# Tiles shared by projection, convolution and attention of a fused network block: early z loads, early first rotation, padding rows stored by 88 partitions

## What was changed

Six tiles now live across the three stages: the four-entry ring of the convolution, which is also attention's exponentials and in the projection the normalisation input of batch 0 (`pt`); the high and low rotated planes (`qk`); and the rotation's work tiles (`ts`, `tq`). With the ring in place during the projection, SyncE issues the eight loads of the first four convolution entries of batch 0 at step 50 of 64. In the convolution, the first 440 of 512 columns of the first plane are rotated by GpSimd, with a ScalarE copy for the high part, once 22 of the 26 entries are kept; VectorE rotates the other 72 columns at the start of attention. The padding rows are stored at step 2, from 88 and 24 partitions, one row of 3 KB each. The rope table is loaded in the convolution of batch 0, since a slot of z lies in its tile before. GpSimd makes the low weights of channel 1 after the first low rows, where they came first. Left out of the diff are lines in which only the layout of a tile is written in another way. In the stage behind attention (`project_mix`) two more tiles move into `pt`.

```diff
-def front(nc, x, wqkv, bqkv, zd, t, T, conv_t, cb, conv_b, consts):
...
+def front(nc, x, wqkv, bqkv, zd, t, T, conv_t, cb, conv_b, consts, rope, shared, z_in):
...
         NB = len(order) * WT
-        X = g.sb("x", [P, B, C, FH, W])
+        xf = shared.tq
+        zero = shared.ts[0:ZP].rearrange("p a j w -> p (a j w)")[:, 0:3 * H]
+        X1 = g.sb("x1", [P, C, FH, W])
         Wr = g.sb("wr", [P, SR, FH, 3, H])
-        Wt = [g.sb(f"wt_{k}", [P, SW, FH, 3, H], F32R) for k in ("high", "low")]
+        Wm = [g.sb(f"wt_{k}", [P, SW - 1, FH * 3 * H], F32R) for k in ("high", "low")]
+        flat = [a.rearrange("p s j w -> p (s j w)") for a in (shared.qk[0][:, :], shared.qk[1][:, :])]
+        Wt = [[Wm[k][:, s] for s in range(SW - 1)] + [flat[1][:, k * FH * 3 * H:(k + 1) * FH * 3 * H]] for k in range(2)]
         bias = g.sb("bias", [P, 3, C, H])
-        xf = g.sb("xf", [P, FH, W])
-        xn = [g.sb(f"xn_{k}", [P, SX, FH, W], F32R) for k in ("high", "low")]
-        z = g.sb("z", [P, SZ, 3, H])
-        zero = g.sb("zero", [C, 3 * H])
-        avg = g.sb("avg", [P, P])
-        st = g.sb("bn", [P, B, C * FH, 6])
+        xn = [shared.qk[0][:, k * SX:(k + 1) * SX] for k in range(2)]
+        zm = g.sb("z", [P, SZ - 2, 3 * H])
+        spare = shared.ts[:, :, :, :].rearrange("p a j w -> p (a j w)")[:, 3 * H:]
+        avg, st = spare[:, 0:P], spare[:, P:P + B * C * FH * 6].rearrange("p (b k s) -> p b k s", b=B, s=6)
+        z = [zm[:, 0], zm[:, 1], spare[:, P + B * C * FH * 6:][:, 0:3 * H], rope[:, :, :].rearrange("p k w -> p (k w)")[:, 0:3 * H]]
         mv = g.sb("mv", [P, B, GROUPS, 2])
...
+        def rows_of(b, c, n=1):
...
+            if b == 0:
+                return shared.pt[:, c * FH * W:(c + n) * FH * W].rearrange("p (r w) -> p r w", w=W)
+            return X1[:, c:c + n].rearrange("p c h w -> p (c h) w")
...
                     src = x[b, 2 * k:2 * k + 2].rearrange("c (h p) w -> p (c h) w", p=P)
-                    sp.dma_start(X[:, b, 2 * k:2 * k + 2].rearrange("p c h w -> p (c h) w"), src).then_inc(x_in[b][k], 16)
+                    sp.dma_start(rows_of(b, 2 * k, 2), src).then_inc(x_in[b][k], 16)
...
                         sp.dma_start(dst, src).then_inc(consts_in, 16)
-                    if n == 24:
+                    if n == 2:
                         sp.wait_ge(set_up, 1)
...
                             for lo, hi in ((0, CW_HALO), (CW_HALO + W, ZROWS)):
-                                sp.dma_start(zd[b0, lo:hi].rearrange("w c j f -> c w (j f)"),
-                                             zero[:, :].rearrange("p (o f) -> p o f", o=1).broadcast_to([C, hi - lo, 3 * H])).then_inc(pad_out, 16)
+                                sp.dma_start(zd[b0, lo:hi].rearrange("w c j f -> (w c) (j f)"), zero[0:(hi - lo) * C, :]).then_inc(pad_out, 16)
+                    if n == PREFETCH_AT:
+                        sp.wait_ge(z_out[0], (place(0, C - 1) + 1) * 16)
+                        sp.wait_ge(x_full, place(0, C - 1) + 1)
+                        sp.wait_ge(pad_out, 64)
+                        for p in range(CW_SLOTS):
+                            load_entry(sp, zd, 0, shared.pt, p, p, z_in[p])
                     if n in (8, 12, 16, 20):
...
                     dst = zd[b, CW_HALO + q * P:CW_HALO + (q + 1) * P, c]
-                    sp.dma_start(dst.rearrange("w j f -> w (j f)"), z[:, n % SZ].rearrange("p j f -> p (j f)")).then_inc(z_out[n % SZ], 16)
+                    sp.dma_start(dst.rearrange("w j f -> w (j f)"), z[n % SZ]).then_inc(z_out[n % SZ], 16)
                 for s in range(SZ):
                     sp.wait_ge(z_out[s], NB // SZ * 16)
-                sp.wait_ge(pad_out, 64)
                 sp.wait_ge(consts_in, 16 * len(consts))
...
-                nc.gpsimd.memset(zero[:, :], 0.0).then_inc(set_up, 1)
+                nc.gpsimd.memset(zero, 0.0).then_inc(set_up, 1)
                 nc.gpsimd.memset(avg[:, :], 1.0 / P).then_inc(set_up, 1)
                 low_weights(0)
-                low_weights(1)
                 for k in range(len(order)):
                     low_rows(k)
+                    if k == 0:
+                        low_weights(1)
                     if k in WHEN:
...
 STAT_AT = C
+PREFETCH_AT = 50
+ZP = (ZROWS - W - CW_HALO) * C
+CW_SLOTS = 4
+EARLY = 440
...
+def load_entry(q, zd, b, ring, k, p, sem):
...
+    for u in range(CW_PER):
+        w0 = k * CW_W + u * CW_OUT
+        at = (p * CW_PER + u) * 3 * H
+        q.dma_start(ring[:, at:at + 3 * H], zd[b, bass.ds(w0, CW_IN)].rearrange("w c j f -> (w c) (j f)")).then_inc(sem, 16)
...
+class Shared:
...
+    def __init__(self, g):
+        self.pt = g.sb("pt", [P, WT * (HEADS // FH) * W])
+        self.qk = [g.sb(f"qk_{k}", [P, 4, 2, W], F32R) for k in ("high", "low")]
+        self.ts = g.sb("ts", [P, 2, 2, W])
+        self.tq = g.sb("tq", [P, 2, W])
...
-def conv_qkv(nc, ctx, b, zd, T, cb, Q):
+def conv_qkv(nc, ctx, b, zd, T, cb, Q, rope, shared, z_in, tab):
     g = Scope(nc, ctx, f"cv{b}")
-    SL, PS = 4, 2
-    Zc = g.sb("z", [P, SL, CW_PER, 3, H])
+    SL, PS = CW_SLOTS, 2
+    Zc = shared.pt
     pc = g.ps("pc", [P, PS, 3, 512])
     NI, REST = divmod(CW_N // CW_PER, SL)
-    z_in = g.sems("z_in", SL)
+    rope_in = g.sem("rope_in")
+    swapped, rot, whole_made, high_made, low_made = (g.sem(k) for k in ("swapped", "rot", "whole_made", "high_made", "low_made"))
     done, kept = g.sems("done", SL), g.sems("kept", PS)
-    NQ = FH * C
+    before_z = [b * (NI + (p < REST)) * 16 * CW_PER for p in range(SL)]
+    whole_entries = EARLY // CW_W
+    early = slice(0, EARLY)
...
                 sp.wait_ge(done[p], i + 1)
-                for u in range(CW_PER):
-                    w0 = (i * SL + p) * CW_W + u * CW_OUT
-                    src = zd[b, bass.ds(w0, CW_IN)].rearrange("w c j f -> (w c) (j f)")
-                    sp.dma_start(Zc[:, p, u].rearrange("p j f -> p (j f)"), src).then_inc(z_in[p], 16)
+                load_entry(sp, zd, b, Zc, i * SL + p, p, z_in[p])
...
                 sp.sem_inc(done[p], 1)
-            with sp.Fori(0, NI) as i:
+            if b:
+                for p in range(SL):
+                    load(0, p)
+            else:
+                for h in range(HEADS // FH):
+                    sp.dma_start(rope[h * DH:(h + 1) * DH], tab["rope"].rearrange("k d w -> d k w")).then_inc(rope_in, 16)
+            with sp.Fori(1, NI) as i:
                 for p in range(SL):
...
                 load(NI, p)
+            for s in range(PS):
+                sp.wait_ge(kept[s], 3 * CW_PER * whole_entries // PS + 1)
+            for k in range(2):
+                sp.dma_start(shared.ts[k:P:2, 0, :, early], Q[1 - k:P:2, 0:2, 0, early]).then_inc(swapped, 16)
...
+        @block.gpsimd
+        def _(pool):
+            cos, sin = (rope[:, k:k + 1, early].broadcast_to([P, 2, EARLY]) for k in range(2))
+            tq, ts = shared.tq[:, :, early], shared.ts[:, 0, :, early]
+            for s in range(PS):
+                pool.wait_ge(kept[s], 3 * CW_PER * whole_entries // PS + 1)
+            if b == 0:
+                pool.wait_ge(rope_in, 16 * HEADS // FH)
+            nc.gpsimd.tensor_tensor(tq, Q[:, 0:2, 0, early], cos, ALU.mult).then_inc(rot, 1)
+            pool.wait_ge(swapped, 32)
+            nc.gpsimd.tensor_tensor(ts, ts, sin, ALU.mult).then_inc(rot, 1)
+            pool.wait_ge(rot, 2)
+            nc.gpsimd.tensor_tensor(tq, tq, ts, ALU.add).then_inc(whole_made, 1)
+            pool.wait_ge(high_made, 1)
+            nc.gpsimd.tensor_tensor(shared.qk[1][:, 0, :, early], tq, shared.qk[0][:, 0, :, early].bitcast(F32), ALU.subtract).then_inc(low_made, 1)
+            pool.wait_ge(low_made, 1)
...
+        @block.scalar
+        def _(act):
+            act.wait_ge(whole_made, 1)
+            nc.scalar.copy(shared.qk[0][:, 0, :, early], shared.tq[:, :, early]).then_inc(high_made, 1)
...
                 s = p % PS
-                pe.wait_ge(z_in[p], (i + 1) * 16 * CW_PER)
+                pe.wait_ge(z_in[p], (i + 1) * 16 * CW_PER + before_z[p])
                 pe.wait_ge(kept[s], before(i, p) * 3 * CW_PER + 1)
...
                             at = (h * CW_PER + u) * TW
-                            ins = nc.tensor.matmul(pc[:, s, j, at:at + TW],
-                                                   Zc[:, p, u, j, h * P:(h + 1) * P], T[:, j], start=True, stop=True)
+                            z0 = (p * CW_PER + u) * 3 * H + j * H + h * P
+                            ins = nc.tensor.matmul(pc[:, s, j, at:at + TW], Zc[:, z0:z0 + P], T[:, j], start=True, stop=True)
                 ins.then_inc(done[p], 1)
...
-def attention(nc, ctx, b, Q, rope, ad, eye, ahead_of_mix):
+def attention(nc, ctx, b, Q, rope, ad, eye, ahead_of_mix, shared):
...
     V_AT, M_AT, AV_LAG = 4, 6, 3
-    qk = [g_.sb(f"qk_{k}", [P, KEPT, 2, W], F32R) for k in ("high", "low")]
+    qk, ts, tq = shared.qk, shared.ts, shared.tq
+    pt = shared.pt[:, :].rearrange("p (t h w) -> p t h w", t=WT, h=HPF)
```

(53 more changed lines are left out.)

## What the kernel has to compute

```
x: (2, 8, 256, 512)                       # batch, channel, feature row, width
y = (x - mean) / std over channel groups     # folded into the first stage
q,k,v[b,c,f,w] = sum_g y[b,c,g,w] * W[c,f,g] + b[c,f]      # _mcl, per channel 256x256
q,k,v = conv over (channel, width), 8->8 channels, 7 taps, pad 3, + bias
q,k   = rope(q), rope(k)                    # t*cos + swapped_pairs(t)*sin, per head of 32 rows
a     = softmax(q k^T / 16);  o = a v       # 2*8*8 heads, 512x512 each
x1    = x + 1x1 conv(_mcl(o))               # then an expert MLP and two spherical 3x3 convolutions
```

## Baseline

| | |
|---|---|
| time, median of three (lowest to highest) | 2405.63 us (2402.81 to 2408.46) |
| the profiled execution, its time / its span | 2402.03 us / 2400.3 us |
| TensorE busy | 2137.0 us, 89% of the span |
| VectorE busy | 1398.5 us, 58% |
| GpSimd busy | 1032.7 us, 43% |
| ScalarE busy | 984.8 us, 41% |
| mean granted TensorE clock | 0.944 of full speed |
| projection stage, first to last product | 33.5 to 189.5 us |
| convolution of batch 0, of batch 1 (products) | 199.2 to 271.5 us, 624.4 to 697.4 us |
| first attention product of batch 0, of batch 1 | 282.9 us, 708.9 us |

### Its profile

How to read it: one execution, slowest core, us unless ns; L and a number is a source line. 1 busy time by engine, 2 the same in 40 slices (tenths; PEclk the granted TensorE clock), 3 DMA queues, 4 the chain that set the end, 5 groups by cost and what they waited for, 6 DMA issues and landing times. The chain is left out here.

```text
span 2400.3 us, 36071 instructions
## 1 busy us (share of the span) xinstructions
PE 2137.0 (89%) x13392; PEld 1456.7 (61%) x13392; DVE 1398.5 (58%) x2090; ACT 984.8 (41%) x1813; POOL 1032.7 (43%) x692
## 2 busy tenths in 40 slices
PE   4898799999778999989599999999999958994998
PEld 3788644444664444434487777877877835663676
DVE  5344567776355777634344444445445459986995
ACT  2320045556003555533353444535545434523551
POOL 3430346673024776423132232323323338854893
PEclk9999789999887999999799999999999978997999
DMA  8647401110650001314524424234243147726782
GB/s 313 201 190 261 155 23 41 41 54 15 201 176 27 28 28 37 128 54 163 193 88 145 146 88 145 95 138 145 94 157 127 53 145 220 212 92 164 209 228 65
DMA packets 132357, 305.01 MB, mean 127 GB/s; under 512 B 16131, under 2 KB 27267, under 8 KB 123875
## 3 DMA queue, kind: packets, MB, share of 16 engines
q1 hardware_dynamic: 114018, 269.26, 34.5%
q10 hardware_dynamic: 18176, 33.56, 4.0%
HBM read 222.38 MB, written 67.80 MB: 121 GB/s over the span
## 5 line engine op out<-in xcount | busy, mean ns | idle before, releaser
L896 DVE TENSOR_REDUCE at_nm<-at_ps_a 128x1 f32<-128x512 f32 x512 | 326.2, 679 | 178.1 <-PE at_ps_a L748 178.1
L1272 DVE TENSOR_TENSOR ml_f_low<-ml_f,ml_f_high 128x512 fp32r<-128x512 f32 x128 | 177.1, 1383 | 389.9 <-ACT ml_f_high L1247 389.9
L1321 POOL TENSOR_TENSOR ml_ht_low<-ml_hf,ml_ht_high 128x512 fp32r<-128x512 f32 x128 | 166.1, 1298 | 544.2 <-ACT ml_hf L1244 544.2
L838 ACT ACTIVATE at_pt<-at_ps_c 128x512 f32<-128x512 f32 x512 | 278.0, 595 | 231.2 <-PE at_ps_c L765 231.2
L1243 ACT ACTIVATE ml_ht_high<-ml_ps_h,ml_b1t 128x512 fp32r<-128x512 f32 x128 | 88.2, 689 | 377.6 <-PE ml_ps_h L1182 316.6
L1193 PE MATMUL ml_ps_o<-ml_f_high,ml_ht_high 128*128 128x512 f32 x512 | 201.4, 393 | 21.1 <-DVE ml_f_low L1272 11.9
L1182 PE MATMUL ml_ps_h<-ml_xt_high,ml_f_high 128*128 128x512 f32 x512 | 205.0, 400 | 10.5 <-issue 7.0
L1182 PE MATMUL ml_ps_h<-ml_xt_low,ml_f_high 128*128 128x512 f32 x512 | 201.9, 394 | 0.0
L1182 PE MATMUL ml_ps_h<-ml_xt_high,ml_f_low 128*128 128x512 f32 x512 | 201.9, 394 | 0.0
L1193 PE MATMUL ml_ps_o<-ml_f_high,ml_ht_low 128*128 128x512 f32 x512 | 199.9, 390 | 0.0
L1193 PE MATMUL ml_ps_o<-ml_f_low,ml_ht_high 128*128 128x512 f32 x512 | 199.7, 390 | 0.0
(11 more groups left out here) (225 smaller groups left out, 5172.7 us busy)
## 6 DMA issues: line engine op xcount, KB each, us to landing
ml_f<-in_L_conv_fc_weight SPq DMA_DIRECT2D x64, 1024.0 KB, 4.9
cv_z<-z_scratch SPq DMA_DIRECT2D x104, 384.0 KB, 3.8
z_scratch<-pj_z SPq DMA_DIRECT2D x64, 384.0 KB, 2.6
at_ts<-at_q SPq DMA_DIRECT2D x64, 256.0 KB, 2.4
sa_xw<-x SPq DMA_DIRECT2D x36, 256.0 KB, 4.7
sb_xw<-x SPq DMA_DIRECT2D x36, 256.0 KB, 4.8
pj_x<-in_x SPq DMA_DIRECT2D x8, 1024.0 KB, 13.4
at_q<-in_x SPq DMA_DIRECT2D x32, 256.0 KB, 3.1
```

Of the source, the lines that this page charges most:

```text
L838: nc.scalar.activation(pt[:, t, h], ps_c[:, e % RING], ACT.Exp).then_inc(emptied, 1)
L896: nc.vector.tensor_reduce(nm[:, g % 2, t, h:h + 1], ps_a[:, e % RING], AX_X, ALU.max, negate=True).then_inc(maxed, 1)
L1272: nc.vector.tensor_tensor(f2p[1][:, s % 2], f2[:, s // CH % 2, s % CH], f2p[0][:, s % 2].bitcast(F32), ALU.subtract).then_inc(f2_low, 1)
L1321: nc.gpsimd.tensor_tensor(hT[1][:, s % 2], hf[:, s % 2], hT[0][:, s % 2].bitcast(F32), ALU.subtract).then_inc(h_low, 1)
```

## A guess before measuring

TensorE was taken to bound the three changed stages, losing time at a few places. The terms summed as 9.5 + 4.5 + 6.5 - 1.5 = 19 us, giving 2386.6 us, expected between 2379 and 2396.

## Measured

Faster: a run takes 0.85% less time than it did.

The changed kernel took 2383.15 us (median of four, 2378.19 to 2384.20) beside 2404.22 us for the kernel before; the ratio is 0.9915, 95% interval 0.9893 to 0.9937, so about 20 us less. The profiled execution took 2378.19 us, with a span of 2376.2 us.

What follows compares the result with a forecast made beforehand.

Steps and rivals of the forecast that it cites:

- the padding: Projection, padding rows: stored from 88 partitions in step 2 they should cost almost nothing; 9 to 10 us go, 9.5 summed.
- the early loads: Start of the first convolution: with four entries in place, 4.5 us of TensorE's 9.7 us wait goes; second batch keeps 13.2 us.
- 1.5 us that they cost: Step 50: eight loads of 384 KB hold up z stores behind them; slots and PSUM buffers absorb most, 1.5 us charged.
- the early rotation: First rotation, 11.5 us of waiting per batch: four operations shrink, saving about 4 us; net 3.2 us, twice: 6.5 us.
- the wait plus what the low clock cost: Behind the padding: TensorE's 7.8 us wait for VectorE, then about five microseconds at clock 0.54, costing some 2 us more.
- The step that missed: First rotation: GpSimd, at 2.35 us for a full plane, should finish about 1 us after the convolution's last result.

## Afterwards

### Why the prediction came out: about 20 us, and where its terms missed

The forecast was 2386.6 us, with 9.5 us from the padding, 4.5 us from the early loads less 1.5 us that they cost, and 6.5 us from the early rotation, 19 us in all. Measured were 2383.15 us, about 20 us less than before, and in the traces 21.6 us less up to the first product behind attention.

**Main cause: the padding rows.** They were stored from a tile of 8 partitions, at 49 GB/s with under half the DMA engines busy (share 0.47), and the z stores queued behind them. VectorE then waited up to 12.0 us for a free z slot (total us, times, longest, in the kernel before):

```profile
DVE pj_z L508 <- DMA z_scratch<-pj_z: 16.9, 2, 12.0
```

TensorE waited 7.8 us for VectorE, and the mean granted clock was 0.54 (mostly the lower of its two levels, 1.2 of 2.4 GHz) in the window of five microseconds in which it came back. With the padding edit alone, in place and source, the kernel took 12 us less (ratio 0.9949, 0.9928 to 0.9970), and the steps behind step 24 came 9.9 us earlier. The forecast of 9.5 us, the wait plus what the low clock cost, had the right size: between steps 24 and 31 the whole change gained 9.8 us (22 us of timeline became 12).

**At step 24 the source decides, not the place.** The forecast put both edits, the place and the 88 partitions, together. Back at step 24 but from 88 partitions the kernel took 2385.49 us, its last z came at 179.7 us (180.8 us in the kernel after) and TensorE did not stall. Also at step 24, with the rows in DRAM written in the same order, but from 11 and 3 partitions, one execution took 2396.27 us, its last z came at 191.4 us and TensorE waited 8.3 us. So the 88 partitions were enough, and the move to step 2 added nothing that can be told. What 8 partitions cost at step 2 stays open. In the one trace they stall there and the last z comes at 189.0 us, but that execution was the longest of five (2392.56 us), and their median of 2385.96 us is only 0.5 us above that of 88 partitions at step 24.

**Early loads: 4.1 to 4.8 us, forecast 4.5.** TensorE's wait ahead of the first convolution fell from 9.7 to 4.9 us, and it was 9.0 us in the kernel after with the early loads and the early rotation taken out; what is left is the last z, its store and the change of stage. The eight loads hold later stores so that VectorE waits 4.9 us once and 4.7 us once for a slot. From step 50 to the last z it took 27.3 us in all three traces without these loads and 27.6 to 28.9 us in the five with them, so they cost 0.3 to 1.7 us, 0.8 us in the kernel after; 1.5 us were charged.

**Early rotation: right in sum, wrong in its halves.** The forecast was 3.2 us in each batch. TensorE's wait fell from 11.5 to 9.4 us in batch 0 (2.1 us) and to 6.7 us in batch 1 (4.8 us), 6.9 us in all. The step that missed is the time of the swap, the DMA that exchanges neighbouring rows, within the convolution of batch 0. It was issued at 249.07 us and landed at 255.0 us, so that GpSimd ended 2.7 us behind the last result and not 1 us; in batch 1 GpSimd waited 1.3 us for it and not 3.9 us, and ended 0.2 us behind. The same rotation took 9.4, 9.2, 7.8, 7.8 and 7.3 us of waiting in batch 0 in five kernels that differ only ahead of it, and the wait follows the swap: from its issue to GpSimd's operation behind it there were 6.0 us in the first two and 4.5, 4.3 and 4.1 us in the others, where GpSimd ended 0.8 to 1.2 us behind the last result, as forecast. There the gain was 3.7 to 4.2 us, and 4.1 to 4.8 us in batch 1 over all five kernels, more than the 3.2 us of the forecast: that the sum came out is in part luck. Why the swap is slow in two of the five was not tried.

**A step that the forecast left out.** GpSimd's operation of 3.42 us on the low weights of channel 1 used to run beside VectorE's statistics, and one tiny operation of VectorE took 2.33 us beside it in place of 0.16 us. With the operation moved behind the first low rows, the first product starts 2.6 us earlier. It all goes again: the weights of channel 2 reach ScalarE at 37.3 us (37.8 us before) however early the products start, so TensorE idles 3.7 us at 41 us, where it idled 1.6 us at 44 us, and comes back at a mean granted clock of 0.57 (44 to 46 us; 1.00 in the kernel before), with its first products of 512 columns at 0.80 and 0.63 us, later ones at 0.39 us; the z of step 4 is 0.8 us later than before. With the old order put back, one execution took 2381.65 us and its last z came at 180.0 us in place of 180.8 us, a difference within what two executions of the same code show.

The Trainium skill's page "SBUF — State Buffer", section "Who interferes with whom", says that a VectorE instruction with two SBUF inputs and a GpSimd instruction that reads SBUF lock each other out for a whole instruction. By that rule the trace agrees: with the old order put back both ended together (25.42 and 25.41 us), and 0.16 us was enough without GpSimd beside it.

### What to carry to other kernels

Judge a small DMA in front of a busy queue by the partitions that it reads: at step 24 0.7 MB stored from 8 partitions cost about 10 us, and eight loads of 384 KB at step 50 cost 0.3 to 1.7 us. When an engine starts sooner, look for the next thing that it needs: here the wait for the weights of channel 2 took the 2.6 us back. Work moved into the tail of another stage pays only as far as its own chain, transfers behind a full queue included, ends before that stage.

### What the runs showed of the hardware

Stores of 3 KB rows whose source was 3, 8 or 11 partitions from partition 0 up ran at 25, 49 and 74 GB/s; those are 1, 2 and 3 groups of four partitions at about 25 GB/s each. The number of busy engines does not explain it. The same rows from 88 partitions, stored at step 24 between 102.4 and 104.9 us, went at 249 GB/s with a share of 0.82, beside 74 GB/s with a share of 0.64 for 11 partitions, so the engines moved far less each while they were busy. The packets show it: one of 3 KB took 120 to 140 ns in 149 of 203 cases in that stretch, and 458 to 480 ns in 142 of 147 cases from 8 partitions in the kernel before (103 to 109 and 111 to 114 us), about four times as long. The sources of few partitions also read each row several times, and this was not tried apart; against it as the whole cause stands that the rate goes by the groups of four and not by the rows that were read (25, 49 and 74 GB/s would be 8.3, 6.1 and 6.7 GB/s a row).

The Trainium skill's page "SBUF — State Buffer", section "Door 1: The DMA port swizzle", states that each group of four neighbouring partitions shares one of 16 ports, which together carry 435 GB/s. An estimate by that page is 27 GB/s a port, so 27, 54 and 82 GB/s for the three sources; the traces show 25, 49 and 74. The Trainium skill's page "DMA: Bandwidth & Descriptors", section "Why a DMA increments its semaphore by 16 and not by 1", says that a transfer runs on the largest number of engines up to 16 that divides the outermost sizes of both its sides: 3, 8 and 11 here, and the shares of 0.18, 0.47 and 0.64 agree with 3, 8 and 11 of 16. By the same rule 88 partitions use 11 engines too, so the two forms with 11 engines differ in their ports.
